# Quantum-style attention with an eight-expert network: circuits mixed on TensorE, biases as bf16 parts, and a new order of each step's work

**Profiler page.** One profiled execution on the slowest core, in us unless ns is written; L12 is line 12 of the kernel. 1 busy time (PEld: TensorE's weight loads), 2 busy tenths in 40 slices (PEclk: granted clock), 3 DMA queues, 4 the chain that ended last, 5 costly groups with the idle time before them and its releaser, 6 DMA issues.

```text
span 1628.7 us, 20010 instructions
## 1 busy us (share of the span) xinstructions
PE 1264.0 (78%) x6269; PEld 952.7 (58%) x6269; DVE 1286.4 (79%) x1606; ACT 789.1 (48%) x1605; POOL 720.8 (44%) x579
## 2 busy tenths in 40 slices
PE   4568988698888988788598988877888887988241
PEld 2336766667576666657377575746657574756131
DVE  5557888988869888888768888996788879888653
ACT  4336455545535555645436465543646465544110
POOL 1261423273435352565534342466625343434654
PEclk9978989889889979989788998979889899989575
DMA  7413232424214151523215142331515142331101
GB/s 207 131 65 101 87 96 56 123 72 126 84 51 118 53 149 36 179 72 107 82 47 165 40 137 59 95 102 56 168 39 156 39 131 78 98 82 34 33 20 45
DMA packets 110670, 147.27 MB, mean 90 GB/s; under 512 B 14921, under 2 KB 84198, under 8 KB 110054
## 3 DMA queue, kind: packets, MB, share of 16 engines
q1 hardware_dynamic: 101350, 125.01, 25.7%
q0 software_dynamic: 8192, 16.79, 3.3%
q10 hardware_dynamic: 1024, 4.20, 2.0%
HBM read 113.81 MB, written 32.13 MB: 90 GB/s over the span
## 4 chain that ended last, share of the span: by engine, by line
PE 45%; DVE 19%; ACT 13%; issue 11%; POOL 9%; DMA 1%; SPq 1%; ACTq 0%; POOLq 0%; DVEq 0%
PE ps_t L720 6%; PE ps_q L720 6%; PE ps_r L760 5%; PE ps_h L643 5%; POOL rows_in L1246 5%; PE ps_r L761 5%; PE ps_f L651 4%; DVE pat L1630 4%; DVE u_sgn L1704 3%; POOL got L1259 2%; DVE prod L1601 2%; PE ps_f L653 2%; ACT hid L1085 2%; ACT u_sgn L1066 2%; PE ps_k L707 2%
## 5 line engine op out<-in xcount | busy, mean ns | idle before, releaser
L1224 POOL TENSOR_TENSOR prod<-expo,vT 128x512 f32<-128x512 f32 x192 | 237.0, 1266 | 426.4 <-ACT expo L1048 265.0
L1216 POOL TENSOR_TENSOR prod<-kq 128x1024 f32<-128x1024 f32 x64 | 149.6, 2359 | 280.1 <-ACT kq L1020 280.1
L643 PE MATMUL ps_h<-turned,w_tile 128*128 128x128 f32 x1248 | 188.5, 298 | 62.3 <-ACT turned L1078 53.4
L643 PEld LDWEIGHTS ps_h<-turned,w_tile 128*128 128x128 f32 x1248 | 168.3, 206 | 105.3 <-ACT turned L1078 83.4
L1606 DVE TENSOR_TENSOR prod<-expo,ps_v 128x2048 f32<-128x2048 f32 x80 | 181.2, 2284 | 57.9 <-PE ps_t L720 35.2
L1630 DVE TENSOR_REDUCE pat<-prod 128x128 f32<-128x2048 f32 x96 | 218.7, 2280 | 9.7 <-POOL prod L1216 8.0
L1085 ACT ACTIVATE hid<-ps_h,w_tile 128x128 f32<-128x128 f32 x624 | 178.0, 369 | 64.3 <-PE ps_h L643 63.2
L1601 DVE TENSOR_TENSOR prod<-ps_q,kq 128x1024 f32<-128x1024 f32 x128 | 150.5, 1217 | 73.6 <-ACT kq L1020 59.4
L760 PE MATMUL ps_r<-sqx,mats 128*128 128x512 f32 x256 | 164.3, 728 | 50.2 <-ACT sqy L1000 31.6
L651 PE MATMUL ps_f<-w_tile,hid 128*128 128x128 f32 x1248 | 176.9, 288 | 4.3 <-ACT turned L1078 4.3
L651 PEld LDWEIGHTS ps_f<-w_tile,hid 128*128 128x128 f32 x1248 | 164.3, 205 | 5.4 <-ACT hid L1085 5.4
(11 more groups left out here) (262 smaller groups left out, 2288.9 us busy)
## 6 DMA issues: line engine op xcount, KB each, us to landing
w_tile<-w_cat SPq DMA_DIRECT2D x156, 514.0 KB
x_tile<-rows_in SPq DMA_DIRECT2D x156, 64.0 KB
rows_out<-turned SPq DMA_DIRECT2D x156, 64.0 KB
rows_in<-u SPq DMA_DIRECT2D x2, 2496.0 KB, 11.9
yacc<-in_L_attn_query_dram SPq DMA_DIRECT2D x16, 256.0 KB, 3.9
out_dram<-yacc SPq DMA_DIRECT2D x16, 256.0 KB, 3.1
x_sb<-in_L_attn_query_dram SPq DMA_DIRECT2D x11, 256.0 KB, 4.3
b_tile<-in_L_ffn_b_dram SPq DMA_DIRECT2D x156, 0.5 KB
```

The lines of the kernel that those rows point to most:

```text
L643: last = nc.tensor.matmul(ps_h[:, c, :], w_tile[:, n % WS, c * P:(c + 1) * P], turned[:, x_turn(n) % FS, 0, :], start=True, stop=True)
L1224: last = pool.tensor_tensor(dst[:, at], w[:, at], v[:, at], ALU.mult)
```

**Timings so far.**

- median of 3 runs: 1625.44 us (1624.0 to 1627.5)
- profiled execution: its own time: 1630.79 us
- profiled execution: span: 1628.7 us
- mean granted TensorE clock, of full speed: 0.873
- VectorE (DVE) busy: 1286.4 us, 79%
- TensorE (PE) busy: 1264.0 us, 78%
- ScalarE (ACT) busy: 789.1 us, 48%
- GpSimd (POOL) busy: 720.8 us, 44%

**Computes.**

```python
xn = _layernorm(x, axis=-1)
qkv = xn @ W_qkv.T + b_qkv                     # heads of 16 elements
normed = head / jnp.maximum(norm, 1e-12)       # for q, k and v
...
for c in range(4):                             # four circuits
    w = amps * jnp.cos(coh_phase)
    co = jnp.einsum('bsij,bsjd->bsid', w, vq) * coh
    amp = jnp.clip(jnp.abs(co), 1e-6, 1.0)
    final = final + sup_w[c] * amp * jnp.exp(1j * ph)
measured = jnp.real(final)
attn = measured @ W_out.T + b_out
ffn = sum over the two chosen experts of cw[e] * (gelu(xn @ W1[e] + b1[e]) @ W2[e] + b2[e])
out = x + attn + ffn
```

**Change tried.**

1. **Mix on TensorE.** `clip_and_mix` clips, then multiplies the whole of `u` (128x2048) by the signs in one instruction. `sum_circuits` and `msum` are gone. TensorE multiplies by four scaled identities `sup_mats` and accumulates in `ps_t` (`mix_circuits`, four matmuls of 128x512 in f32 a block), and `measure` reads `ps_t`.
2. **Biases as bf16 parts.** `b_out` and `b2` are split as `b_qkv` was, into three bf16 parts that sum to the f32 value. `project_out` adds `b_out` through `pick` (96 rows); `tile_down` adds `b2` through `ones_parts` (3 rows), from a table `b2_parts` in DRAM that is written at the start, in three transfers.
3. **One clamp.** `normalise` no longer clamps the root; the sum of squares still is.
4. **Order.** The lists of the four engines are written in another order.

```diff
             def sums ...
+            def mix_circuits(k):
+                pe.wait_ge(mix_ready.sem, mix_ready.value(k))
+                for c in range(NC):
+                    last = nc.tensor.matmul(ps_t.rearrange("p (t c) -> p t c", t=T), sup_mats[:, c, :], u[:, :, c, :],
+                                            start=(c == 0), stop=(c == NC - 1))
+                last.then_inc(msum_psum.sem, 1)
...
-                nc.tensor.matmul(ps_f[:, 1, :], ones[0:1, :], b2_tile[:, n % WS, :], start=False, stop=True).then_inc(turn_psum.sem, 1)
+                nc.tensor.matmul(ps_f[:, 1, :], ones_parts[:], b2_tile[:, n % WS, :], start=False, stop=True).then_inc(turn_psum.sem, 1)
...
-                    last = nc.tensor.matmul(ps_t[:, at], ones[0:1, :], b_out_row[:], start=False, stop=True)
+                    last = nc.tensor.matmul(ps_t[:, at], pick[:], b_parts[:, QKV:QKV + C], start=False, stop=True)
...
-                dve.tensor_scalar(rnorm[:], norm[:], 1e-12, None, ALU.max).then_inc(rnorm_step.sem, 1)
-                dve.wait_ge(rnorm_step.sem, rnorm_step.value(k, 1))
-                dve.reciprocal(rnorm[:], rnorm[:]).then_inc(rnorm_step.sem, 1)
-                dve.wait_ge(rnorm_step.sem, rnorm_step.value(k))
+                dve.reciprocal(rnorm[:], norm[:]).then_inc(rnorm_made.sem, 1)
+                dve.wait_ge(rnorm_made.sem, rnorm_made.value(k))
...
-                for c in range(NC):
-                    dve.scalar_tensor_tensor(u_sgn[:, :, c, :], u[:, :, c, :], sup[:, c:c + 1], u_sgn[:, :, c, :],
-                                             ALU.mult, ALU.mult).then_inc(mix_ready.sem, 1)
+                tt(u[:], u[:], u_sgn[:], ALU.mult, mix_ready)
...
             def measure(k):
-                dve.wait_ge(msum_step.sem, msum_step.value(k))
+                dve.wait_ge(msum_psum.sem, msum_psum.value(k))
...
-            def sum_circuits(k):
-                if k >= 1:
-                    pool.wait_ge(meas_ready.sem, meas_ready.value(k - 1))
-                for c in range(1, NC):
-                    pool.wait_ge(mix_ready.sem, mix_ready.value(k, c + 1))
-                    if c > 1:
-                        pool.wait_ge(msum_step.sem, msum_step.value(k, c - 1))
-                    tt(msum[:], u_sgn[:, :, 0, :] if c == 1 else msum[:], u_sgn[:, :, c, :], ALU.add, msum_step)
```

Of the reordering the diff shows a line or two, VectorE's and GpSimd's:

```diff
+                if exists(n):
+                    turned_states(n)
+                if exists(n):
+                    value_phase(n)
                 for b in combined_at.get(k, [])[0:2]:
                     combine(b)
...
-                for b in combined_at.get(k, [])[2:]:
-                    gather(b)
```

More of the change, by code:

```diff
@@ L1753, in _ @@
                 if exists(k):
-                    products(k, ("pattern", 1))
+                    sums(k, ("pattern", 0))
                 if exists(o):
                     clip_and_mix(o)
+                if exists(k):
+                    products(k, ("pattern", 1))
                 if exists(k):
@@ L1760, in _ @@
                     normalise(n)
+                if routed is not None:
+                    row_numbers(routed)
+                if exists(k):
+                    products(k, ("pattern", 3))
                 if exists(j):
@@ L1805, in _ @@
                     grown_twice(n, 1)
+                if exists(j):
+                    keep_scores(j)
+                for b in combined_at.get(k, [])[2:]:
+                    combine(b)
                 if exists(k):
```

161 lines of the change are left out of this document (89 added, 72 removed).

**Predicted.** A step was taken as DVE's work plus its waits, with PE as full. Savings of 36 (14 steps) + 6 + 3.4 + 4 - 6.5 + 24.6 = 67.5 from 1630.8, less 5.4, gave 1558 us; range 1524 to 1600.

**After the run.** Faster: a run takes 3.8% less time than it did.

The change takes 1564.56 us (median of 8 runs, 1562.39 to 1567.55) against 1626.11 (8 runs) for the kernel before, on the same chip: ratio 0.9622, 95% interval 0.9604 to 0.964, 3.8% faster. The profiled execution took 1567.78 us for a span of 1566.1.

The account below looks back on a forecast made before the run.

Parts of the forecast that it names:

- VectorE's work: On DVE, one 2.29 us multiplication replaces four and the norms' clamp goes: 32.7 us together, 2.0 us a step.
- TensorE's work: On PE, shorter biases gain 4.4 us a step, the mix costs 3.4 at full clock; 3 us worse at low clock.
- `turn_m` no longer stops PE for 3.4 us: In PE's step, this stop goes, but a new 4.6 us idle brings a low-clock piece costing 1.9 us.
- waits 1 to 5: DVE's five waits in one step of the new order: 9.6 us in sum, for a step of 84.7 us.
- wait 4: DVE, ahead of the first pattern product, waits for `q_operands(n, 0)` on PE: 3.5 us, the largest new wait.
- wait 5: DVE, ahead of `spread`, waits for `target_tiles` on PE: 2.6 us.
- Rival 2: The order gives nothing, waits eat DVE's saving, only the end and small terms stay: 31.5 us off, 1594; chance 0.20.
- The steps that differ: Routing steps give 6 us in all, step 7 gives 3.4, the start 4, and step 10 loses 6.5.
- The end, 24.6 us: From step 15, earlier gathers bring the last sum 22 us earlier and the last `combine` 24.6 us earlier.
- Rival 1: Waits fit better, PE at full clock throughout: a step of 81.2 us, 1487 us in all; chance 0.12.
- Rival 3: PE stays at low clock up to `target_tiles`: up to 1779 us; chance 0.07 for over 6.4 us of delay.
- Rival 4: The end gives nothing, the 16 gathers delaying the weighted products instead: 24.6 us back, 1583 us; chance 0.08.

Follow-up runs that it names:

- experiment 8: The change with one wait added, so POOL starts pattern product 2 only after DVE's multiplication of the block before: 1568.4 us, ratio 0.9654.
- experiment 5: The new order of the four lists with the old arithmetic (circuits on DVE and POOL, f32 biases, clamp back): 1610.7 us, ratio 0.9912.
- experiment 2: The change with the mix of the circuits taken back to DVE and POOL, in the new order: 1588.4 us, ratio 0.9766.
- 3: The change with the biases of the expert tiles and of W_out back in f32, in the new order: 1617.6 us, ratio 0.9945.
- 6: The kernel before with only the bf16 biases of the expert tiles and of W_out, in the old order: 1608.4 us, ratio 0.9898.
- experiment 1: The change's arithmetic with all four lists in the old order, the mix behind the third expert tile on PE: 1567.3 us, ratio 0.9636.
- 10: The change with `q_operands(n, 0)` put ahead of the sums of unit 3 again on PE: 1562.7 us, ratio 0.9607.
- 9: The change with ACT's head of the step as before, tile 1's copy and expert tile 0 ahead of signs and root: 1588.6 us, ratio 0.9755.

**Why the prediction came out, and where it failed.**

The time is 6.6 us from the forecast of 1558, and that is in part luck, since errors cancel. Between the two profiled spans 62.6 us are gone where 67.5 were forecast: in the 14 intervals 45.5 for 38.9, at the start minus 1.3 for 4, at the end 18.5 for 24.6. The medians in us, with each part of the arithmetic in each order:

| arithmetic | old order | new order |
|---|---|---|
| as before | 1626.1 | 1610.7 |
| biases alone | 1608.4 | 1588.4 (one clamp) |
| mix and one clamp, without the biases | not run | 1617.6 |
| all of it | 1567.3 | 1564.6 |

With the new arithmetic the new order as a whole is worth 3 us, which these runs can't tell from nothing; with the old arithmetic it is worth 15. Term by term:

- **VectorE's work.** The one multiplication was mis-sized: 3.42 us for 2.29, and I had named "above 3 us" as a sign of being wrong. The bound above, 3.9, held in the mean but not for one instruction (4.30). That cost nothing (experiment 8), which shows the worse error, the premise "the step is DVE's work plus its waits", read as if a microsecond off DVE came off the step. Ahead of `spread`, in the change, it comes off nothing.
- **TensorE's work, "about even".** Sizes right (0.15 for 0.16 a bias, 3.7 for 3.4 a mix, 5.1 us a step for 4.4), their worth wrong. The biases are 53 us in the change, and 18 by themselves. Either part without the other gives little: the biases without the mix 18 us in the old order and 22 in the new one (experiment 5 against 2), the mix without the biases nothing in the new order (experiment 5 against 3, which is 7 us slower). Together, with the clamp, they give 59 and 46. I had added up parts that need each other. The mix by itself in the old order was not run.
- **`turn_m` no longer stops PE for 3.4 us.** I saw the wait and the 9 us of low clock behind it, and took the gain away again for a new piece of low clock. Measured, the step's clock went from 0.90 to 0.96: the new piece is there (3.20 us of idle, then 3.5 us at 0.51, the first row below), the old one is gone, and from the mix to the end of `turn_m` the clock is full (the second row). The mean clock of the whole execution moves with the mix in each pair: 0.888 to 0.912 in the old order (experiments 6 and 1), 0.877 to 0.906 in the new one (experiment 2 and the change), 0.867 to 0.894 without the biases (5 and 3). In the last pair the time does not fall with it, so the clock alone does not explain the gain. No run holds the clock fixed, so its share is not shown.

```profile
852.80:856.30 3.50, 3.50 (x19) 3.16 (x18) 3.47 (x3) 1.53 (x5) 3.04 (x3) 0.51 0.38 94
856.80:874.00 17.20, 15.35 (x108) 12.37 (x106) 12.58 (x15) 10.95 (x24) 8.53 (x8) 1.00 0.57 176
```

- **The order: waits 1 to 5.** Sizes near: 3.43 us for 3.5 (wait 4), mostly 2.2 to 4.4 for 2.6 (wait 5), 3.20 for the 4.6 of idle between tiles 0 and 1. Their worth failed: take wait 4 away and nothing comes (10); take the idle time away and 24 us are lost (9). The length of a wait is not what its removal gives.
- **36 us in 14 steps.** 45.5 measured with the 3 special terms in it (38.9 forecast: 36 + 6 + 3.4 - 6.5). In the old order the arithmetic alone gave 52.0, and the new order then took 6.5 back. Rival 2, "the order gives nothing", was right that the new order gives the steps nothing beyond the arithmetic, and wrong on the rest: it had the waits eat DVE's saving too and kept only 31.5 us, the end and the small terms, for 1594. The arithmetic alone is worth 59 us.
- **The steps that differ.** The 9.6 us of the interval of step 7 (107.7 to 98.1) came for the most part with the arithmetic (99.8 in the old order), so its 3.4 us of softmax work were not what moved it. The wait of 6.5 us for POOL in step 10 is in the trace at 7.60 us, but the two intervals there are 2.8 us shorter and 3.7 longer than before, 190.7 together, and with the new arithmetic in the old order 193.1: it cost no time against the other order. The 4 us at the start did not come.
- **The end, 24.6 us.** 18.5 measured from the clip of block 14 on (125.3 to 106.8). Of these 10.2 come with the arithmetic in the old order (115.1) and 8.3 with the order; its two moves alone are 7.3. What falls short is the chain to the last sum. Counted from that clip (1503.4 before, 1459.2 now), POOL's product behind the gathers is done 2.9 us earlier (34.5 to 31.6) and not 6. Then POOL stands idle 8.37 us until block 11 is combined, and the 16 gathers take 21.8 us, not 20. So the weighted products start 61.8 us behind the clip where my walk had 55.6 (1559 less 1503.4), and the last sum starts 14.0 us earlier (97.2 to 83.2), not 22. DVE's wait for the gathers of block 13 has fallen from 14.27 to 2.88 us, and that of block 14 is still 7.86. In the last block DVE waits 6.87 us for the mix, which takes 6.8 us at a clock of 0.54 where POOL's sums took 5; those 2 us I had counted.
- **The other rivals.** Rival 1, a step of 81.2 us: it is 85.97. Rival 3, the low clock all the way to `target_tiles`: did not come. Rival 4, nothing from the end: its two moves give 7 us, less than a third of the 24.6.

The rule of the Trainium skill on table loads (ScalarE: Activation LUTs, What ACT_TABLE_LOAD costs), about 2.66 us a switch, is not borne out here: a load takes 1.28 us and the root starts 1.30 after the load's start, as in the earlier trace rows.

```profile
846.63 1.28 ACT L996 ACT_TABLE_LOAD   x1
847.93 0.28 ACT L996 ACTIVATE norm<-ss 128x96 f32<-128x96 f32 x1
```

What I should have weighed was another page. By the Trainium skill (SBUF — State Buffer, Who interferes with whom) a VectorE instruction with two operands in SBUF and a GpSimd instruction that reads SBUF exclude each other for the whole instruction, and the one that starts first wins. The trace agrees: 4.30 us where POOL was first, 2.29 where DVE was, and 2.29 always once POOL waits (experiment 8)., with one operand in PSUM, gave the right time for a multiplication that POOL does not meet, and could not show what POOL does to one with two operands in SBUF.

What stays open: which of the four lists costs the 1 to 3 us that a plain step of the new order has over the old one (85.5 to 86.7 against 82.5 to 84.7), how much of the gain is the clock's, and what the clamp is worth.

**What to carry to other kernels.**

Before adding up savings, ask of each engine's piece who waits for it in the same step, and price the parts of a change together: in this kernel, whose two engines are both near 80%, relieving one alone gave some 1% or nothing, and relieving both nearly 4%. Put work that must go to an idle engine into that engine's longest wait, and count the clock behind that wait with it. Compare steps by sums over several intervals, since a reordering shifts the point at which one cuts, and look for an order's own gain at the end of the program, where nothing follows it.

**What the runs showed of the hardware.**

How far the exclusion between DVE and POOL reaches was unexpected. In experiment 1 the order lets small instructions meet POOL's product, DVE and POOL in turn:

```profile
284.03 4.34 DVE L1426 TENSOR_TENSOR moments<-stats 128x4 f32<-128x4 f32 x3
```

```profile
283.71 4.64 POOL L1231 TENSOR_TENSOR prod<-kq 128x1024 f32<-128x1024 f32 x2 [8.42 <-ACT kq L1034]
```

Three small operations on 128x4 elements, 0.16 us each elsewhere, take 4.34 us together, nearly all the time that POOL's pair lasts. The clip is 1.33 us in the mean in the change and 2.13 in that kernel. There it takes 2.48 to 2.73 us in the 11 cases in which a pattern product of POOL had begun 0.7 to 1.0 us before it, and 1.22 in the other 5; once POOL waits (experiment 8) it is 1.22 us in all 16. Such stalls stand in busy time, not among the waits, so that an engine's share looks full with them in it.
